# Routed experts in pairs of tiles: 256-row products and a written-out program

## The edit

- An expert's rows are padded to 256 instead of 128: `PAIR` = 256, `MP` = (12544 + 8 x 255) / 256 = 56 pairs, so `MT` = 112 tiles instead of 106. `route` numbers pairs (a shift by 8 instead of 7, 56 columns instead of 106 in the expert table), `list_expert_nodes` has 112 columns instead of 106.
- One step of `experts` is a pair. POOL gathers two tiles per step; PE transposes four blocks; the f16 split covers 512 columns; the hidden layer is 24 products of 256 moving columns for a pair; GELU is 4 instructions of 256 columns; the GELU split covers 1024 columns; the result is two times 12 products of 256 columns; `y_rows` covers 2 x 256 columns and the store 256 rows.
- The hidden layer of a pair takes two PSUM banks (banks 2 to 5 for two pairs), the result one (6 and 7), the transposes one (0 and 1). `g` and `gT` move to `agg`, which is free by then.
- The loops of PE, ACT and DVE are gone: the programs of all 56 pairs are written out. Each engine loads one register per pair, PE between hidden(q) and result(q-1).
- PE's order is hidden(q), result(q-1), transpose(q+2); the lag of the result is one pair. DVE's is g_split(q), x_split(q+2), y_rows(q-1).

```diff
-MT = (2 * NP + EXPERTS * (P - 1)) // P
-MT += MT % 2
+PAIR = 2 * P
+MP = (2 * NP + EXPERTS * (PAIR - 1)) // PAIR
+MT = 2 * MP
...
-    def experts_of(engine, tile, n):
+    def expert_of(engine, q):
-        _, regs = nc.values_load_multi_w_load_instructions(c.tile_expert[0:1, ds(tile, n)], engines=[engine.engine],
+        _, regs = nc.values_load_multi_w_load_instructions(c.pair_expert[0:1, q:q + 1], engines=[engine.engine],
                                                            min_val=0, max_val=EXPERTS - 1)
-    def turns(engine, body, back, n):
-        body(0, [None] * back + experts_of(engine, 0, n - back) if n > back else None, True, False)
-        with engine.Fori(0, (MT // 2 - 2) // 3) as r:
-            q = r * 3 + 1
-            e = experts_of(engine, q * 2 - back, 4 + n)
-            for j in range(3):
-                body(q + j, e[2 * j:2 * j + n], False, False)
-        q = MT // 2 - 1
-        body(q, experts_of(engine, q * 2 - back, n), False, True)
+    def hidden_bank(b, m):
+        return c.psum[:, 2 + 2 * b + m // 2, (m % 2) * PAIR:(m % 2 + 1) * PAIR]
...
+            for q in range(MP):
+                if q >= 2:
+                    gp.wait_ge(turned, q - 1)
+                for t in range(2):
+                    gp.indirect_dma_start(out=x[:, q % 2, t, :], out_offset=None, in_=c.xn2_tab,
+                                          in_offset=bass.IndirectOffsetOnAxis(
+                                              ap=c.node_of[:, 2 * q + t:2 * q + t + 1], axis=0)
+                                          ).then_inc(x_ready[q % 2], 16)
...
+            for q in range(MP + 1):
+                if q < MP:
+                    g_split(q)
+                if q + 2 < MP:
+                    x_split(q + 2)
+                if q >= 1:
+                    y_rows(q - 1, expert_of(v, q - 1))
...
-                            last = pe.matmul(c.psum[:, 2 + b, m * P:(m + 1) * P],
+                            last = pe.matmul(hidden_bank(q % 2, m),
                                              c.w1_16[:, ds(e, 1), k, wp, m * P:(m + 1) * P].rearrange("p e n -> p (e n)"),
-                                             xT[:, b, xp, k * P:(k + 1) * P], start=(n == 1), stop=(n == 6))
+                                             xT[:, q % 2, xp, k, :], start=(n == 1), stop=(n == 6))
...
+                for t in range(2):
+                    n = 0
+                    for m in range(HM):
+                        at = m * PAIR + t * P
+                        for wp, gp in PARTS:
+                            n += 1
+                            last = pe.matmul(result_bank(q % 2)[:, t * D:(t + 1) * D], gT[:, q % 2, gp, at:at + P],
+                                             c.w2_16[:, ds(e, 1), m, wp, :].rearrange("p e n -> p (e n)"),
+                                             start=(n == 1), stop=(n == 3 * HM))
...
+            e = {0: expert_of(pe, 0)}
+            for q in range(MP + 1):
+                if q < MP:
+                    hidden(q, e[q])
+                if q + 1 < MP:
+                    e[q + 1] = expert_of(pe, q + 1)
+                if q >= 1:
+                    result(q - 1, e.pop(q - 1))
+                if q + 2 < MP:
+                    turn_x(q + 2)
```

More of the change, by code:

```diff
@@ L2426, in route @@
     where = part.take([EXPERTS])
-    tile_no = part.take([MT])
-    inside, later = part.take([MT]), part.take([MT])
-    t_expert = part.take([MT])
+    pair_no = part.take([MP])
+    inside, later = part.take([MP]), part.take([MP])
+    p_expert = part.take([MP])
     const, vec, pe_done = c.sem("route_const"), c.sem("route_vec"), c.sem("route_counts")
@@ L2497, in _ @@
             do(v.tensor_tensor(rank, in_tile, total.rearrange("p e t -> p t e"), ALU.add))
[L2499 removed]
+            do(v.tensor_scalar(where, upto[:, :, NT - 1], float(PAIR - 1), None, ALU.add))
             do(v.tensor_copy(count_i, where))
[L2501 removed]
+            do(v.tensor_scalar(count_i, count_i, 8, None, ALU.arith_shift_right))
             do(v.tensor_copy(ntile, count_i))
@@ L2604, in experts @@
     part.at, part.words = EXPERTS * HM * D, SCR - 4 * NT - MT
[L2605 to L2609, removed]
+    x = part.take([2, 2, D])
+    xT = part.take([2, 2, 2, PAIR], F16)
+    y = part.take([2, 2, D])
     b2 = part.take([EXPERTS, D])
-    agg = c.agg.rearrange("p a b -> p (a b)")
+    spent = Carver(c.agg.rearrange("p a b -> p (a b)"), 3 * NP)
+    g = spent.take([2, HM * PAIR])
+    gT = spent.take([2, 2, HM * PAIR], F16)
     loaded, x_ready = c.constants.sem, [c.sem(f"moe_x_loaded{b}") for b in range(2)]
@@ L2663, in _, with x_high_part @@
         @block.scalar
         def _(a):
[L2665 to L2673, removed]
+            def x_high_part(q):
+                a.wait_ge(turned, q + 1)
+                a.activation(xT[:, q % 2, 0, :, :].rearrange("p k n -> p (k n)"), x_turned(q % 2), ACT.Copy, scale=XS
+                             ).then_inc(x_high, 1)
@@ L2678, in gelu @@
                 ins.then_inc(g_ready, 1)
[L2680 to L2688, removed]
+            x_high_part(0)
+            x_high_part(1)
+            for q in range(MP):
+                gelu(q, expert_of(a, q))
+                if q + 2 < MP:
+                    x_high_part(q + 2)
@@ L2707, in y_rows, with g_split @@
[L2707 to L2711, removed]
+            def g_split(q):
+                v.wait_ge(g_ready, q + 1)
+                if q >= 2:
+                    v.wait_ge(y_ready, q - 1)
+                v.tensor_scalar(gT[:, q % 2, 0, :], g[:, q % 2, :], XS, None, ALU.mult).then_inc(g_high, 1)
+                v.wait_ge(g_high, q + 1)
+                v.scalar_tensor_tensor(gT[:, q % 2, 1, :], g[:, q % 2, :], XS, gT[:, q % 2, 0, :], ALU.mult, ALU.subtract
+                                       ).then_inc(g_low, 1)
@@ L2712, in y_rows @@
+            def y_rows(q, e):
+                v.wait_ge(y_ready, q + 1)
+                if q >= 2:
+                    v.wait_ge(stored[q % 2], q // 2 * 16)
+                v.scalar_tensor_tensor(y[:, q % 2, :, :], result_bank(q % 2).rearrange("p (t d) -> p t d", d=D),
+                                       1.0 / (XS * WS), b2[:, ds(e, 1), :].broadcast_to([P, 2, D]), ALU.mult, ALU.add
                                        ).then_inc(y_out, 1)
             v.wait_ge(loaded, c.constants.at(16))
-            x_split(0, 0)
@@ L2716, in _ @@
[L2716 to L2729, removed]
+            x_split(0)
@@ L2731, in _, with turn_x @@
+            x_split(1)
+            for q in range(MP + 1):
[5 more added lines that the diff above has]
+                    y_rows(q - 1, expert_of(v, q - 1))
         @block.tensor
         def _(pe):
-            def turn_x(i, b, pair):
-                pe.wait_ge(x_ready[b], (pair + 1) * 16)
+            def turn_x(q):
+                pe.wait_ge(x_ready[q % 2], (q // 2 + 1) * 32)
@@ L2735, in turn_x, with hidden @@
                 for k in range(2):
-                    last = pe.transpose(c.psum[:, b, k * P:(k + 1) * P], x[:, b, k * P:(k + 1) * P], c.ident[:])
+                    for t in range(2):
+                        at = k * PAIR + t * P
+                        last = pe.transpose(x_turned(q % 2)[:, at:at + P], x[:, q % 2, t, k * P:(k + 1) * P], c.ident[:])
                 last.then_inc(turned, 1)
[L2739 to L2744, removed]
+            def hidden(q, e):
+                pe.wait_ge(x_low, q + 1)
+                if q >= 2:
+                    pe.wait_ge(g_ready, q - 1)
@@ L2753, in hidden @@
                 last.then_inc(h_ready, 1)
[L2755 to L2765, removed]
-                last.then_inc(y_ready, 1)
@@ L2768, in _, with result @@
[L2768 to L2781, removed]
-                result(MT - 2 + b, b, MT // 2 - 1, e[b])
+            def result(q, e):
+                pe.wait_ge(g_low, q + 1)
+                if q >= 2:
+                    pe.wait_ge(y_out, q - 1)
+                for t in range(2):
+                    n = 0
[6 more added lines that the diff above has]
+                                             start=(n == 1), stop=(n == 3 * HM))
+                last.then_inc(y_ready, 1)
```

62 lines of the change are left out of this document (31 added, 31 removed).

## The computation

```
_, idx = jax.lax.top_k(gate_scores, 2)
mask = jax.nn.one_hot(idx, 8).sum(axis=-2)
h = jax.nn.gelu(einsum('td,edh->teh', x, W1) + b1)      # 256 -> 512
y = einsum('teh,ehd->ted', h, W2) + b2                  # 512 -> 256
out = einsum('ted,te->td', y, mask)
```

## Where the time went without the edit

| | |
|---|---|
| time, median of 3 runs | 3913.05 us (3907.21 to 3926.09) |
| the profiled execution | 3914.52 us, its span 3912.5 us |
| mean granted TensorE clock | 0.852 |
| busy: PE, PEld, DVE, ACT, POOL | 2895.7, 2100.6, 2438.1, 1150.3, 1600.9 us |
| the experts stage, from the first gather to the last product | 1984.3 to 2428.7 us |

### Its profile

One profiled execution on the slowest core, in us unless ns is written; L12 is line 12 of the kernel. 1 busy time (PEld: TensorE's weight loads), 2 busy tenths in 40 slices (PEclk: granted clock), 3 DMA queues, 4 the chain that ended last, 5 costly groups with the idle time before them and its releaser, 6 DMA issues. The chain is left out here.

```text
span 3912.5 us, 65256 instructions
## 1 busy us (share of the span) xinstructions
PE 2895.7 (74%) x20538; PEld 2100.6 (54%) x20539; DVE 2438.1 (62%) x7299; ACT 1150.3 (29%) x2487; POOL 1600.9 (41%) x1642
## 2 busy tenths in 40 slices
PE   2552588886897878838478887128999996897898
PEld 1450355554484545528467776017777774666454
DVE  6965788866344444346854444768878872777544
ACT  1202122332240011103223333134444431342654
POOL 1001577764005777722012222657777762333000
PEclk9665688999998899868679998559999997998999
DMA  4103344444014554444312222564444434111000
GB/s 143 71 32 117 115 139 137 157 151 146 11 53 162 160 162 149 141 149 141 133 52 64 64 64 90 179 219 128 131 125 128 131 101 155 38 38 51 17 23 28
DMA packets 234860, 420.22 MB, mean 107 GB/s; under 512 B 33861, under 2 KB 174585, under 8 KB 229403
## 3 DMA queue, kind: packets, MB, share of 16 engines
q0 software_dynamic: 70848, 193.16, 17.0%
q1 hardware_dynamic: 149186, 168.67, 12.9%
q10 hardware_dynamic: 14620, 55.77, 3.9%
HBM read 317.69 MB, written 99.78 MB: 107 GB/s over the span
## 5 line engine op out<-in xcount | busy, mean ns | idle before, releaser
L1155 POOL DMA_INDIRECT scr<-xn_table,src_i x476 | 454.4, 955 | 185.1 <-issue 162.2
L1155 POOL DMA_INDIRECT scr<-h_table,src_i x392 | 372.8, 951 | 326.8 <-issue 325.6
L1155 POOL DMA_INDIRECT xnT<-xn_table,src_i x392 | 376.2, 960 | 258.0 <-issue 222.3
L1000 PE MATMUL psum<-scr 128*128 128x128 f32 (+1 forms) x3472 | 353.0, 258 | 90.6 <-issue 79.8
L1000 PEld LDWEIGHTS psum<-scr 128*128 128x128 f32 (+1 forms) x3472 | 329.9, 154 | 134.0 <-issue 98.2
L2659 POOL DMA_INDIRECT scr<-xn_table,scr x106 | 100.9, 952 | 390.5 <-PE psum L2736 324.5
L2750 PE MATMUL psum<-scr,xnT 128*128 128x128 f16 x2544 | 201.7, 235 | 64.8 <-issue 60.3
L1007 DVE SCALAR_TENSOR_TENSOR agg<-psum,agg 128x256 f32 (+1 forms) x196 | 95.3, 486 | 235.1 <-PE psum L994 215.1
L2750 PEld LDWEIGHTS psum<-scr,xnT 128*128 x2544 | 179.6, 104 | 83.2 <-issue 69.5
L3949 PE MATMUL psum<-scr 128*128 128x512 f16 (+2 forms) x1197 | 207.7, 327 | 16.6 <-ACT scr L3887 9.8
L781 ACT ACTIVATE scr<-scr,agg 128x128 f16<-128x128 f16 x510 | 186.3, 397 | 90.5 <-DVE scr L764 84.1
(11 more groups left out here) (504 smaller groups left out, 6707.6 us busy)
## 6 DMA issues: line engine op xcount, KB each, us to landing
adjacency_table<-agg ACTq DMA_DIRECT2D x13, 1568.0 KB, 6.2
scr<-adjacency_table ACTq DMA_DIRECT2D x13, 1568.0 KB, 7.4
expert_results<-scr SPq DMA_DIRECT2D x106, 128.0 KB, 1.7
scr<-xnT_table SPq DMA_DIRECT2D x98, 128.0 KB, 2.7
xnT<-xnT_table SPq DMA_DIRECT2D x2, 5376.0 KB, 22.7
agg<-in_L_ffn_W SPq DMA_DIRECT2D x16, 512.0 KB, 9.7
scr<-xn_table,src_i POOLq DMA_INDIRECT x476
x_table<-scr SPq DMA_DIRECT2D x14, 512.0 KB, 3.1
```

Of the source, the lines that this page charges most:

```text
L1000: last = pe.matmul(bank[b][:, s, :], lhs, hot[:, hot_b, t, :], start=(t == 0 and n == 0), stop=(t == CT - 1 and n == pieces - 1))
L1155: g.indirect_dma_start(out=rows[:, u, t, :], out_offset=None, in_=table, in_offset=bass.IndirectOffsetOnAxis(ap=index(t), axis=0)).then_in ...
```

## On the chip

New time over old: 0.9721, so faster.

The changed kernel takes 3804.86 us (median of 4 runs, 3794.55 to 3809.73) against 3912.44 us: ratio 0.9721, 95% interval 0.9704 to 0.9739. Five more runs in a later comparison gave 3798.68 us, ratio 0.9682 (0.9668 to 0.9695). The profiled execution after is the fastest of its four, 3794.55 us with a span of 3792.8; the one before had 3914.52.

What follows compares the result with a forecast made beforehand. PE set the pace, idle on issue and below full clock; its array would become the bound. 318.1 + 5.6 + 7 + 1.2 = 331.9 us against 440.0, 108.1 less, so 3805; range 3790 to 3842.

Steps and rivals of the forecast that it cites:

- The pair: PE's products per pair: hidden 2.62 us, result 2.62, transposes 0.44, together 5.68; 56 pairs 318.1 us.
- The sequencer: On PE per pair, 4.9 to 5.0 us, hidden under 5.68; as rival, up to 52 us exposed, chance 0.14.
- The 0.1 us per pair added for exposure: Allowance for sequencer work on PE not hidden under queued products: 5.6 us in all.
- the pauses and the half clock: PE idle on issue at loop round heads, 60.3 us, with slowed products after; both to go with the loop.
- Padding: Six more padding tiles for PE, 17.2 us, included in the 318.1 us for 56 pairs.
- Start and end: Stage ends: 7 us (4 to 10) for gathers, half clock and GELU table; 1.2 us for the last result's wait.
- The steps on ACT and DVE: Per pair: GELU 1.6 us, split high part 0.70, low part 1.22; DVE 3.3 plus a register, ACT 2.2.
- The chain: Hidden to result through ACT and DVE: 3.8 us, covered by 5.68; as rival it sets the pace, 3850, chance 0.05.
- Code loading: Rival: written-out programs need about 32 instruction packets, PE stopping at each; 134 us, 3939, chance 0.05.

Runs made afterwards that it cites:

- the one whose clock rose earlier: The changed kernel, unaltered, run again beside a version kept warm by unused products: 3798.68 us, stage 324.4 us.
- the looped kernel: The changed kernel with its pairs put back in a loop on PE, ACT and DVE: 3831.46 us, ratio 0.9761.
- the mended run: The changed kernel with 128-column hidden products sharing addresses, start flag set only on the first of two neighbouring products: 3792.11 us, one run.
- the one with shared addresses: The changed kernel with each 256-column hidden product made as two of 128, still 16 address computations per pair: 3803.57 us, ratio 0.9693.
- the kernel with own addresses: The changed kernel with 128-column hidden products, each tile with its own register, 32 address computations per pair: 3906.77 us, ratio 0.9963.
- the runs with more loads: The changed kernel with unused register loads added per pair on PE: one more 3790.56 us, two more 3809.44 us.
- the 20 unused products: The changed kernel with 20 unused 256-column products on PE and one unused GELU on ACT before the first transposes: 3791.31 us, ratio 0.9685.

## Review

### Why the prediction was right, and where its terms were not

3805 was forecast and 3804.86 measured. The mechanism held: PE's array is the bound after the change, at the period that was worked out, and what the change removed is work of PE's sequencer.

- **The pair.** 5.68 us forecast, 5.68 measured, hidden 2.62 against 2.63, and no pause but the first and last. 24 products of 256 columns cost what the result's did.
- **The sequencer.** The sum of 4.9 to 5.0 us was too high: the result needs 8 address computations per pair, not 16 (448 in the trace for 56 pairs), since both tiles share them. The lead of some 15 products read from the earlier trace rows is 17 here. The 0.1 us per pair added for exposure was not there, so the sum for the steady part was 5.6 us too long. The conclusion, that loads hide under queued products, is shown by one more load per pair that leaves the period at 5.68.
- **What the loop cost.** The prediction put the pauses and the half clock beside the sequencer's bound as losses of their own that go with the loop. Here its reading was incomplete: writing the programs out alone gives 4.5 us of the stage's 112, and a loop around pairs takes back 13. Both losses have one cause, a sequencer with more work per tile than the array, and most of that work is address computations: 16 x 0.124 and 8 x 0.112, 2.9 us of the 4.06 of a tile written out. With 32 per pair for hidden instead of 16 (and a second load), everything else of the change in place, the stage is back at 432.9 us.
- **Padding.** 17 us forecast; four more pairs at 22.3 us give 17 for three.
- **Start and end.** 7 and 1.2 us forecast. The end measured 1.21. The start: 327.9 - 318.1 - 1.2 = 8.6 us in the profiled execution, and about 5 in the one whose clock rose earlier.
- **The steps on ACT and DVE.** 1.57 us for the GELU (1.6 taken), 0.69 for the high part (0.70), 1.23 for the low part (1.22). The chain is covered.
- **The rivals.** No pause on issue in the changed kernel, so the sequencer is not its bound, though with two more loads per pair 0.24 us of its work shows. The chain shows only at both ends. Code loading: 29 packets came (32 forecast) and no wait goes with one. The Trainium skill's rule that straight-line code is fetched ahead ("Runtime: NRT & Kernel Launch", section "Instruction fetch mechanics") agrees with this trace. The Trainium skill's floor of about 600 ns for a register load ("DMA: Bandwidth & Descriptors", section "Latency and other measured facts") does not agree: 56 loads took 0.295 to 0.312 us.

That the total came out within 0.2 us is luck. In the profiled execution the stage was 4.0 us shorter than the 331.9 forecast, 5.6 too much for the sequencer against 1.6 too little for the start, and nearly 8 more were gone ahead of the stage and behind it, where the forecast had 0: 3794.55 instead of 3806.4. The median met the forecast because this execution is the fastest of the four and lies 10.3 us below it.

### What to carry to other kernels

When "issue" stands ahead of products whose operands are chosen by a register, count the address computations for the work that they feed, not the products. Here each costs the sequencer 0.125 us and serves 1.5 products of the hidden layer: 0.08 us of array work at 128 columns (0.056 a product), a loss, but 0.16 at 256 (0.109 a product). Order the work so that neighbours share an address; the run with 48 small products and 16 addresses is nearly as fast as the one with 24 large ones. What the sequencer can hide is bounded by its lead of 17 products, an estimate of 1.9 us at 256 columns and 0.95 at 128. Remove the loop last: with enough work per address most of its head hides, and with too little, writing the program out only spreads the same wait.

### What the runs showed of the hardware

- PE's sequencer runs ahead of the array by at most 17 products, each here with a weight load of its own. It stood from 2098.05 to 2099.91 in the looped kernel and from 2108.95 to 2110.37 in the changed one, and went on both times when 17 were left that had not begun. The count is 17 at most of the hidden addresses with products of 128 columns too (695 of 813 in the mended run), and never more. In the kernel before it was 5 or less at 1159 of 1506 (2010 to 2400 us).
- The distance from one address computation to the next is 0.124 us where 1.5 products go with each and mostly 0.124 to 0.129 where 3 do (hidden(0) of the changed kernel and of the one with shared addresses, while the lead is under 17), so issuing a product costs the sequencer next to nothing.
- A load of one register takes 0.30 us; of three, 0.77. Loads of one register can be slower: 0.45 at the median in the kernel with tiles written out, and 0.7 to 0.8 for most second loads right behind a first in the kernel with own addresses, where the second and third of the runs with more loads took 0.30. Why stays open. In the kernel before, the load of 8 registers took 0.59 and 2.1 us in turn from round to round. Its start in the list moves by 24 bytes each round, and the slow ones are those that don't start at a multiple of 16 bytes from the start of the list; no run tested this.
- With 3.22 us of idleness between the 20 unused products and the first transposes, the granted clock fell from 1.00 to 0.50 at 1990.67, 0.85 us after these transposes began. With 0.16 us ahead of them it stayed at 1.00.
